# Four norms of a decoder block applied by ScalarE instead of VectorE, and the gate's mix made per 512 tokens

**Trace summary.** One profiled execution on the slowest core, in us unless ns is written; L12 is line 12 of the kernel. 1 busy time (PEld: TensorE's weight loads), 2 busy tenths in 40 slices (PEclk: granted clock), 3 DMA queues, 4 the chain that ended last, 5 costly groups with the idle time before them and its releaser, 6 DMA issues.

```text
span 864.6 us, 8425 instructions
## 1 busy us (share of the span) xinstructions
PE 629.7 (73%) x2341; PEld 347.2 (40%) x2355; DVE 614.9 (71%) x1750; ACT 219.0 (25%) x549; POOL 63.9 (7%) x98
## 2 busy tenths in 40 slices
PE   8988897988999997860000058999999965828683
PEld 4335685654444443420000055454444422515353
DVE  3885779492679889508997916424556798989777
ACT  2652334323333332540000020224333321110100
POOL 1000111020000010450000010001000000000002
PEclk9998998999999999795555558999999997568796
DMA  9600000000000000037225400007003600100002
GB/s 307 218 1 1 1 1 0 1 1 0 1 0 1 0 0 1 15 66 157 25 42 113 153 2 1 1 0 292 0 1 104 257 29 24 74 1 0 1 1 97
DMA packets 30226, 43.03 MB, mean 50 GB/s; under 512 B 13964, under 2 KB 25536, under 8 KB 27492
## 3 DMA queue, kind: packets, MB, share of 16 engines
q1 hardware_dynamic: 29868, 41.63, 16.1%
q10 hardware_dynamic: 312, 0.85, 0.4%
HBM read 35.58 MB, written 6.90 MB: 49 GB/s over the span
## 4 chain that ended last, share of the span: by engine, by line
PE 47%; DVE 36%; issue 9%; ACT 4%; DVEq 2%; DMA 1%; POOL 0%; SPq 0%; POOLq 0%; ACTq 0%
PE PS L684 26%; DVE Rw L1370 4%; PE PS L734 3%; DVE acc L1343 3%; DVE stat L1106 3%; PE PS L986 2%; DVE less L1492 2%; PE PS L1040 2%; DVE less L1485 2%; DVE Rw L1366 2%; PE PS L992 2%; PE PS L889 2%; DVE X L1135 2%; DVEq L418 2%; DVE pr L1339 1%
## 5 line engine op out<-in xcount | busy, mean ns | idle before, releaser
L684 PE MATMUL PS<-XT,gateT 128*128 128x512 f32 x288 | 124.3, 592 | 0.7 <-issue 0.7
L684 PE MATMUL PS<-XT 128*128 128x512 f32 x256 | 114.8, 595 | 0.6 <-ACT XT L503 0.6
L898 PE MATMUL PS<-iotaf,ones 1*128 x52 | 15.0, 355 | 121.6 <-DVE Zi L1429 112.2
L451 POOL TENSOR_TENSOR rstd<-ve,nhalf 128x4 f32<-128x4 f32 x28 | 34.0, 1213 | 662.0 <-DVE ve L1111 662.0
L684 PEld LDWEIGHTS PS<-XT,gateT 128*128 128x128 f32 x288 | 54.4, 190 | 68.5 <-issue 68.5
L684 PEld LDWEIGHTS PS<-XT 128*128 128x128 f32 x256 | 46.9, 190 | 51.2 <-issue 49.6
L581 ACT ACTIVATE gs<-PS 128x512 f32<-128x512 f32 x72 | 43.0, 597 | 87.9 <-PE PS L684 85.7
L898 PEld LDWEIGHTS PS<-iotaf,ones 1*128 1x128 f32 x52 | 12.9, 306 | 124.5 <-issue 124.5
L649 ACT ACTIVATE PS<-PS 128x512 f32<-128x512 f32 x64 | 37.2, 582 | 91.8 <-PE PS L684 91.8
L1339 DVE TENSOR_TENSOR pr<-gs,Vh 128x512 f32<-128x512 f32 x64 | 43.7, 687 | 16.9 <-ACT gs L581 16.9
L986 PE MATMUL PS<-less,ones_h 128*128 128x512 bf16 x150 | 46.5, 432 | 6.0 <-DVE tied L1488 5.3
(11 more groups left out here) (223 smaller groups left out, 1123.1 us busy)
## 6 DMA issues: line engine op xcount, KB each, us to landing
pwt_sb<-fn_process_input_weights SPq DMA_DIRECT2D x16, 1024.0 KB, 6.2
gateT<-in_L_attn_gate_W_t SPq DMA_DIRECT2D x1, 2304.0 KB, 11.2
XT<-in_x_t SPq DMA_DIRECT2D x4, 512.0 KB, 7.5
X<-in_x SPq DMA_DIRECT2D x1, 2048.0 KB, 14.0
XT<-n_L_ffn_input_patterns_t SPq DMA_DIRECT2D x1, 2048.0 KB, 14.2
op<-in_L_ffn_output_patterns SPq DMA_DIRECT2D x1, 2048.0 KB, 17.2
out<-X SPq DMA_DIRECT2D x4, 512.0 KB, 3.0
wave_d<-bigt SPq DMA_DIRECT2D x1, 1728.0 KB, 15.6
```

Source lines behind the costliest of these rows:

```text
L451: nc.gpsimd.tensor_tensor(rstd[:, 4 * g:4 * g + 4], ve[:, 4 * g:4 * g + 4], nhalf[:, :], ALU.pow).then_inc(made, 1)
L684: last = nc.tensor.matmul(dst, a, b_, start=i == 0, stop=i == len(parts) - 1)
```

**Timings so far.**

| what | before |
|---|---|
| time, median of 3 runs | 867.01 us |
| the profiled execution | 866.33 us, span 864.6 us, mean granted clock of TensorE 0.854 of full speed |
| TensorE busy | 629.7 us (73% of the span) |
| VectorE busy | 614.9 us (71%) |
| ScalarE busy | 219.0 us (25%) |
| GpSimd busy | 63.9 us (7%) |
| chain that ended last | TensorE 47%, VectorE 36%, ScalarE 4% |
| application of the norms (L1135) | 96 instructions, 33.2 us, 409 ns each |
| the power on GpSimd (L451) | 28 instructions, 34.0 us, 1,213 ns each |
| copies of transposed tiles by ScalarE (L503) | 80 instructions, 26.6 us, 373 ns each |

**Computes.**

```python
x = _layernorm(x + _L0_attn_ref(x, ...))     # norm 1
x = _layernorm(x + _L0_xattn_ref(x, ctx))    # norm 2
x = _layernorm(x + _L0_ffn_ref(x, ...))      # norm 3
x = _layernorm(x + _L1_attn_ref(x, ...))     # norm 4
x = _layernorm(x + _L1_xattn_ref(ctx, x))    # norm 5
x = _layernorm(x + _L1_ffn_ref(x, ...))      # norm 6

# inside _L0_ffn_ref: both mixes read the token and its predecessor
xr = mu_r * x + (1.0 - mu_r) * x_prev        # the mix for the gate
xk = mu_k * x + (1.0 - mu_k) * x_prev        # the mix for the keys
r = jax.nn.sigmoid(jnp.einsum('btc,dc->btd', xr, W_r))
```

**Modification.** In norms 1, 2, 5 and 6 GpSimd now makes two numbers per row, the inverse deviation and a shift (minus the mean, times the inverse deviation), in three small operations instead of one. ScalarE writes X as `res * rstd + shift`, four tiles in one call of `normed`; VectorE's `apply` stays for norms 3 and 4. The mix for the gate, before made for 1,024 tokens at a time, is made for 512; the mix for the keys stays as it was.

```diff
+            def inv_std_shift(seen, made, g):
+                c = slice(4 * g, 4 * g + 4)
+                pool.wait_ge(seen, g + 1)
+                nc.gpsimd.tensor_scalar(nmean[:, c], mv[:, c, 0], -1.0, None, ALU.mult).then_inc(made, 1)
+                nc.gpsimd.tensor_tensor(rstd[:, c], ve[:, c], nhalf[:, :], ALU.pow).then_inc(made, 1)
+                pool.wait_ge(made, 3 * g + 2)
+                nc.gpsimd.tensor_tensor(shift[:, c], nmean[:, c], rstd[:, c], ALU.mult).then_inc(made, 1)
...
+            def normed(n, g):
+                act.wait_ge(sd[n], 3 * g + 3)
+                for j in range(4):
+                    t = 4 * g + j
+                    nc.scalar.activation(X[:, t, :], res[:, g % 2, j, :], ACT.Identity, scale=rstd[:, t:t + 1], bias=shift[:, t:t + 1]).then_inc(xo[n], 1)
...
 # ScalarE, norm 1
-            for t in range(NT):
-                x_copy(TP_X1, 1, t)
+            for g in range(NG):
+                normed(1, g)
+                for t in range(4 * g, 4 * g + 4):
+                    x_copy(TP_X1, 1, t)
             for p in range(NT // 2 + 1):
...
+                if p >= 4 and p % 2 == 0:
+                    normed(2, p // 2 - 2)
+            normed(2, NG - 1)
             for t in range(NT):
                 x_copy(TP_X2, 0, t)
...
 # ScalarE, norm 5
-            for t in range(TB):
-                x_copy(TP_X5, 1, t)
+            for g in range(2):
+                normed(5, g)
+                for t in range(4 * g, 4 * g + 4):
+                    x_copy(TP_X5, 1, t)
...
-        BEHIND[6] += [("turn", t) for t in range(TB, TB + 4)]
-        BEHIND[7] += [("turn", t) for t in range(TB + 4, NT)]
+        BEHIND[6] += [("norm", 2)] + [("turn", t) for t in range(TB, TB + 4)]
+        BEHIND[7] += [("norm", 3)] + [("turn", t) for t in range(TB + 4, NT)]
...
 # ScalarE, norm 6, at the end of its list
+            for g in range(NG):
+                normed(6, g)
...
 # TensorE, matmuls of the gate
-                if t % TB == 0:
-                    pe.wait_ge(mix_sb, 2 * (t // TB) + 2)
+                if t % 4 == 0:
+                    pe.wait_ge(mix_sb, 2 * (t // 4) + 2)
...
 # VectorE: apply(1, ...), apply(2, ...), apply(5, ...) and apply(6, ...) are gone; the mixes
-            for n in range(2):
-                for b in range(B):
-                    dve.wait_ge(tp_out, TP_X2 + TB * b + TB)
...
+            for g in range(NG):
+                dve.wait_ge(tp_out, TP_X2 + 4 * g + 4)
+                c0, m0, m1 = G * g, 1 - g % 2, G * (g % 2)
+                if g:
+                    dve.wait_ge(mix_sb, 2 * g)
+                for k in range(2):
+                    tick(V.tensor_scalar(mtmp[:, k, m1 + m0:m1 + G], XT[0][:, k, c0 + m0 - 1:c0 + G - 1], omm[:, k, 0:1], None, ALU.mult))
+                settle()
+                for k in range(2):
+                    V.scalar_tensor_tensor(out=mixT[:, k, c0:c0 + G], in0=XT[0][:, k, c0:c0 + G], scalar=mus[:, k, 0:1], in1=mtmp[:, k, m1:m1 + G],
+                                           op0=ALU.mult, op1=ALU.add).then_inc(mix_sb, 1)
+            for b in range(B):
...
```

More of the change, by code:

```diff
@@ L82, in decoder @@
         rstd = sb(top, "rstd", [P, NT])
+        nmean = sb(top, "nmean", [P, NT])
+        shift = sb(top, "shift", [P, NT])
         ctxH = [[sb(top, f"ctxH{b}{h}", [HF, D]) for h in range(2)] for b in range(B)]
@@ L451, in inv_std @@
                 nc.gpsimd.tensor_tensor(rstd[:, 4 * g:4 * g + 4], ve[:, 4 * g:4 * g + 4], nhalf[:, :], ALU.pow).then_inc(made, 1)
-            for n in (1, 2, 3):
+            def inv_std_shift(seen, made, g):
[5 more added lines that the diff above has]
+                nc.gpsimd.tensor_tensor(shift[:, c], nmean[:, c], rstd[:, c], ALU.mult).then_inc(made, 1)
+            for n in (1, 2):
                 for g in range(NG):
-                    inv_std(vr[n], sd[n], g)
+                    inv_std_shift(vr[n], sd[n], g)
+            for g in range(NG):
+                inv_std(vr[3], sd[3], g)
             for g in range(NG):
@@ L481, in _ @@
             for g in range(NG):
-                inv_std(vr[5], sd[5], g)
+                inv_std_shift(vr[5], sd[5], g)
             pool.wait_ge(pm[5], NT)
@@ L492, in _ @@
             for g in range(NG):
-                inv_std(vr[6], sd[6], g)
+                inv_std_shift(vr[6], sd[6], g)
         @block.scalar
@@ L631, in behind @@
             def behind(job):
-                if job[0] == "turn":
+                if job[0] == "norm":
+                    normed(5, job[1])
+                elif job[0] == "turn":
                     x_copy(TP_X5, 1, job[1])
@@ L823, in keys @@
                     u = 2 * g + m
-                    pe.wait_ge(mix_sb, 4 + 2 * (g // 2) + 2)
+                    pe.wait_ge(mix_sb, 2 * NG + 2 * (g // 2) + 2)
                     if u >= 2:
@@ L1002, in behind @@
                     make_row(job[1])
-                else:
+                elif job[0] == "rank":
                     rank(job[1], job[2])
@@ L1210, in _ @@
                 norm(1, g, plus_x(1))
-                if g:
-                    apply(1, g - 1)
-            apply(1, NG - 1)
             def summed(t, dst):
@@ L1229, in _ @@
                 if p % 2 == 1 and p >= 3:
[L1230 to L1233, removed]
+                    norm(2, p // 2 - 1, summed)
             norm(2, NG - 1, summed)
-            apply(2, NG - 2)
-            apply(2, NG - 1)
             dve.wait_ge(ld_vec, 64)
@@ L1241, in _ @@
             tick(V.memset(mtmp[:, :, 0:1], 0.0))
-            for n in range(2):
-                for b in range(B):
-                    dve.wait_ge(tp_out, TP_X2 + TB * b + TB)
[L1245 to L1254, removed]
+            for g in range(NG):
+                dve.wait_ge(tp_out, TP_X2 + 4 * g + 4)
[9 more added lines that the diff above has]
+            for b in range(B):
+                c0 = L * b
+                dve.wait_ge(mix_sb, 2 * NG + 2 * b)
+                for k in range(2):
+                    tick(V.tensor_scalar(mtmp[:, k, 1:L], XT[0][:, k, c0:c0 + L - 1], omm[:, k, 1:2], None, ALU.mult))
+                settle()
+                for k in range(2):
+                    V.scalar_tensor_tensor(out=XT[0][:, k, c0:c0 + L], in0=XT[0][:, k, c0:c0 + L], scalar=mus[:, k, 1:2], in1=mtmp[:, k, :],
+                                           op0=ALU.mult, op1=ALU.add).then_inc(mix_sb, 1)
             def squares(g):
@@ L1471, in _ @@
                 norm(5, 2 * b + 1, warped)
-                apply(5, 2 * b)
-                apply(5, 2 * b + 1)
             dve.wait_ge(c_ok, 5)
@@ L1616, in _ @@
             out_kept(1)
[L1617 to L1624, removed]
+            for b in range(B):
+                for g in range(2):
+                    last_norm(b, g)
         block_stack.close()
```

**Forecast.** The four norms were given different limits: VectorE's pace in norms 1 and 2, hidden applications newly exposed in norm 5, the tail in norm 6. 867.0 - 1 + 4.4 + 0.7 gave about 871 us, within 866.0 to 875.0.

**Effect.** Slower: a run takes 1.8% more time than it did.

The changed kernel took 883.46 us, the median of four runs (880.63 to 883.86), against 866.62 us for the kernel before (four runs) on the same chip. The ratio is 1.0184, with a 95% interval of 1.0154 to 1.0213: about 16 us slower, where 4 us slower had been forecast.

The account below looks back on a forecast made before the run.

Parts of the forecast that it names:

- the wrong sign: Norms 1 and 2 with the gate: the forecast had these stages together give 1 us, a gain.
- Norm 1 ends 1.5 us earlier, because two applications leave VectorE's chain.: Norm 1: two applications less, against a longer GpSimd chain and ScalarE's last group, bring its end forward by about 1.5 us.
- this very rule: Norm 5: the second group's application stands behind the first group's copies, which wait for the transposes; 1.5 us exposed.
- In norm 2 the last variance comes 2.7 us earlier still, by the applications taken from VectorE.: Norm 2: VectorE's applications of 1.3 to 1.4 us leave the chain, so the last variance comes 2.7 us earlier still.
- The 16 copies follow the last application, and the gate's first matmul stands behind the 16 transposes, so that these two stages give 1 us.: Norm 2 to gate: sixteen copies at 0.48 us end near 141.5 us, against gate matmuls from 142.02 before; 1 us gained together.
- The smaller mix, per 512 tokens, keeps up but can't start the gate.: Ahead of the gate: the smaller mix keeps up with the copies but can't start the gate's matmuls.
- In norm 5 three applications stand open, 1.5 us each, 4.4 in all.: Norm 5: formerly hidden applications now stand behind or ahead of copies, exposing 1.5 us three times, 4.4 us lost.
- Norm 6 loses 0.7 us.: Norm 6: power, two small operations and 1.6 us of ScalarE follow the last variance, 3.5 us instead of 2.8.
- Four applications take 1.6 us on ScalarE.: All four norms: 1.6 us a group on ScalarE, estimated from its copies of a tile, two in 0.65 us, plus a handover.

**Why the prediction was right on the side and wrong on the size.**

The main cause of the 16 us: ScalarE takes its list in order, and the change put the applications at places in it where they wait for TensorE through the copies ahead of them, or make TensorE wait through the copies behind them. With the same instructions in a better order in that list the kernel took 867.59 us, 0.16% above the kernel before (interval -0.02% to +0.33%), where the change took 883.46. That kernel has the smaller mix as well, which by itself brought the old kernel to a ratio of 0.9973; so an estimated 4 us stay lost even in the better order, most of it in norm 1.

That the time went up was forecast, but on the strength of norms 5 and 6 alone; for norms 1 and 2 the forecast had the wrong sign, and there lie 10 of the 13 us by which it fell short.

The Trainium skill, page "TensorE: Matmul & The Clock Gate", section "Architectural detail: the array is 16× 32×32, not 1× 128×128", says that ScalarE's and VectorE's queues are strictly first in, first out. The trace agrees: norm 1's second group had its shift at 91.70 us and was applied at 96.42, behind copies that waited for a transpose.

Point by point (a stretch is the time between two starts of instructions that both kernels have: norm 1's ends with the first maximum of the layer behind it, norm 2's with the gate's first matmul, norm 5's with the first row copied for the ranking):

- *Norm 1 ends 1.5 us earlier, because two applications leave VectorE's chain.* This step failed first. Norm 1's stretch became 6.1 us longer, 29.6 us instead of 23.5. The step counted what leaves VectorE, and not what stands ahead of the applications in ScalarE's list: four copies, which couldn't start before TensorE's first transpose at 94.5 us. VectorE then lost 4.65 us waiting for the buffer. For norm 5 the prediction had used this very rule. With norm 1 alone put back on VectorE the stretch was 24.1 us. With the better order on ScalarE it was still 27.6: ScalarE, at 28% over the span, was busy for 10.54 of the 12.70 us of norm 1's transposes in the changed kernel (95.0 to 107.7 us), and in the better order two groups are still applied between the copies. How much of the 4.1 us left there is that and how much the lower clock (0.63) stays open.
- *In norm 2 the last variance comes 2.7 us earlier still, by the applications taken from VectorE.* Failed. From the layer's first maximum to the last variance it took 31.3 us before (103.6 to 135.0) and 30.8 after (109.8 to 140.6). Inside the loop the second group's application ran from 130.85 to 132.83 us on the chain, and the exponentials of the last two tiles started behind it: what left VectorE's chain came back in ScalarE's.
- *The 16 copies follow the last application, and the gate's first matmul stands behind the 16 transposes, so that these two stages give 1 us.* Right in mechanism, wrong in the sum: the forecast's own figures, 142.02 less about 141.5 us, give half a us, and the stretch became 4.8 us longer. The gate's first matmul began at 153.05 us, right behind the last transpose. The copies took 9.3 us (144.39 to 153.66) where I had put 0.48 us each, 7.7 in all. Before the change two copies came every 0.97 us at a granted clock of 1.00; here they came every 1.21, with a mean granted clock of 0.60 from 144.4 to 155.5 us, most of it at the lower of the two levels, 1.2 of 2.4 GHz. With norm 2 alone put back the stretch up to the gate was 37.7 us, against 43.2 after the change and 38.4 before.
- *The smaller mix, per 512 tokens, keeps up but can't start the gate.* Right for the changed kernel, where the transposes end last. By itself the smaller mix made the old kernel faster: ratio 0.9973 (0.9952 to 0.9995).
- *In norm 5 three applications stand open, 1.5 us each, 4.4 in all.* Right in mechanism, too small: 7.1 us (71.4 instead of 64.3). The first cost 1.5 us, the two between the matmuls 1.95 each (10.51 us became 14.40 for the two steps), and a term was missing: in the wider gap ahead of the first matmuls TensorE was busy for 2.70 of 5.5 us, the next 5 us had a granted clock of 0.66 (before the change 1.00), and 88 matmuls took 32.90 us instead of 31.20. With norm 5 put back alone, and with the applications moved earlier in ScalarE's list, they took 31.20.
- *Norm 6 loses 0.7 us.* About right: 1.0 us. GpSimd's two new operations took 0.2 us each.
- *Four applications take 1.6 us on ScalarE.* They took 1.96 to 2.09. I took the length from copies out of PSUM; one application was 591 ns, one copy 370.

The Trainium skill, page "ScalarE: Activation LUTs", section "What ACT_TABLE_LOAD costs", prices an activation at 186 ns, 0.833 ns per element, and some 93 ns for each operand that holds one value per row. By that section of the Trainium skill, 256 elements with scale and bias per row come to an estimate of 585 ns, and the trace agrees: 591 ns.

In sum, by the stretches of the profiled executions: norms 1 and 2 with the gate were to give 1 us and lost 9.0 (6.1 + 4.8 - 1.9), which is 10.0 of the 13 us missed (17.1 measured there, 4.1 forecast); norm 5 was short by 2.7 and norm 6 by 0.3.

**What to carry to other kernels.**

Before an operation is moved to an engine with idle time, read what stands ahead of it in that engine's list and when the last of that can start; then read what stands behind it and who waits there. A share of 25% busy says nothing on that: here the same instructions cost 16 us or about 1, by their order alone (in both cases with the gain of the smaller mix in it), and in the stage that lost most, norms 1 and 2, ScalarE was the busy engine: 10.54 of 12.70 us during norm 1's transposes. When a group's work is split between two engines in a ring (apply, transpose, copy), put the applications ahead of copies that can't start yet, and ahead of the moment at which the other engine needs them. Where the copies of the same stage already fill that engine, order gives back only a part: 2.0 of 6.1 us in norm 1.

**What the runs showed of the hardware that was not expected.**

- The lower clock showed in ScalarE's pace, and not in the length of its copies: one copy out of PSUM took 373 ns on average before the change and 370 after it, but two came every 0.97 us where TensorE's transposes had a granted clock of 1.00 (136.9 to 138.9 us before the change), and every 1.21 us at the lower level (145.6 to 152.9 us after it).
- A full clock alone brought nothing. With added matmuls that kept TensorE busy, the granted clock was 1.00 instead of 0.65 in norm 1's transposes, and the kernel took 883.55 us instead of 883.46. Norm 1's stretch was 1.8 us shorter and norm 2's 1.8 us longer; what the added matmuls cost is in that, so it is not the clock's share.
- The lower clock moved between stages: before the change it fell on the gate's first matmuls (0.66 from 142 to 150 us), after it on the transposes ahead of them (0.60 from 144.4 to 155.5 us, the gate's first eight matmuls among them), and the rest of the gate's matmuls ran at 1.00. That may be a part of the 1.9 us by which the gate's stretch became shorter; no run shows it by itself.
